# Softmax weights on the normalised tokens, ov applied in channels, in a ViT block on one core

### What does this kernel compute?

```python
# 64 images, 196 tokens each, 256 channels
h = patches @ W.T + b + pos                     # (64, 196, 256), patches of 768 pixels
n = layernorm(h)
scores = einsum('bsd,de,bte->bst', n, qk, n) / 16
attn = softmax(where(causal, scores, -inf))
h = h + einsum('bst,btd,de->bse', attn, n, ov)
n = layernorm(h)
prev = n shifted by one token
xr, xk = mu_r * n + (1 - mu_r) * prev, mu_k * n + (1 - mu_k) * prev
out = h + sigmoid(xr @ Wr.T) * (square(relu(xk @ Wk.T)) @ Wv.T)
```

### Which lines change?

The values stage and its two splits go. h is brought to token layout in two fp32r parts (hH, hL). The exps are divided by their row sums in place, and after their transpose they are scaled by 1/std of the key's token. Then `weighted` makes Z = h(tokens).T times the weights, with channels in partitions, Z is split, and `attention` applies ov to it in channels, so that the sum with h is a sum of two tiles in channel layout. h2 is turned to tokens only for its statistics, which are read from PSUM. The first half of the second LayerNorm (x2_scaled) moves from VectorE to GpSimd. hT has three buffers, rstdX two. The loop's body has 6 pairs in place of 2, and the orders of all engines in head, loop and tail are new.

```diff
-FROM, LOOPED, UNROLL = 5, 24, 2
+FROM, LOOPED, UNROLL = 5, 24, 6
...
 # TensorE
-            def values(a, i, last=None):
...
-                    for t in (2 * i, 2 * i + 1):
-                        ts = slice(t * TT, (t + 1) * TT)
-                        for c in range(DC):
-                            mm = three_pass(psB[0:TT, i, (t % 2) * D:(t % 2 + 1) * D],
-                                            (xnTH[:, c, ts], xnTL[:, c, ts]), (ovH[:, c, :], ovL[:, c, :]),
-                                            c == 0, c == DC - 1)
...
-            def attention(a, i, last=None):
...
-                    for q in range(2):
-                        for j in range(q + 1):
-                            b = slice((q + j) * TT, (q + j + 1) * TT)
-                            mm = three_pass(psA[0:TT, i, q * D:(q + 1) * D], (PTH[:, i, b], PTL[:, i, b]),
-                                            (VH[:, 2 * i + j, :], VL[:, 2 * i + j, :]), j == 0, j == q)
+            def weighted(a, i, last=None):
...
+                    for m in range(DC):
+                        e = slice(m * 128, (m + 1) * 128)
+                        for j in range(2):
+                            o = psB[:, i, m * T + j * TT:(m + 1) * T]
+                            keys = slice(0, T) if j == 0 else slice(T, 3 * TT)
+                            mm = three_pass(o, (hH[k][:, 2 * i + j, e], hL[k][:, 2 * i + j, e]),
+                                            (PTH[:, i, keys], PTL[:, i, keys]), j == 0, j == 1)
...
+            def attention(a, m, last=None):
...
+                    to_d(psA, m, (ovH, ovL), (ZH, ZL)).then_inc(s_o, 1)
...
-                        mm = pe.transpose(o, h2[a.side()][:, t, c * 128:(c + 1) * 128], ident[0:TT, 0:TT])
+                    turn(a, h2T[a.side()], psA, j).then_inc(s_y2, 1)
...
             def step(s):
-                embeds(s + 1, 1, range(3), ())
-                embeds(s + 1, 1, range(3, PC), ())
+                embeds(s + 2, 0, range(3), (0, 1))
+                project_kv(s + -3, 1)
                 attention(s + -1, 0)
                 attention(s + -1, 1)
-                project_r(s + -4, 0)
-                by_token(s + 1, 0)
-                project_r(s + -4, 1)
-                by_token(s + 1, 1)
-                project_q(s, 0)
-                project_q(s, 1)
-                values(s, 0)
-                values(s, 1)
-                project_kv(s + -4, 0)
-                scores(s, 0)
-                scores(s, 1)
-                project_kv(s + -4, 1)
-                turn_h2(s + -2, 0)
-                project_k(s + -3, 0)
-                turn_h2(s + -2, 1)
-                embeds(s + 2, 0, range(3), (0, 1))
-                turn_exp(s, 0)
                 embeds(s + 2, 0, range(3, PC), (2,))
-                project_k(s + -3, 1)
-                turn_exp(s, 1)
+                turn_h2(s + -1, 0)
+                embeds(s + 2, 1, range(3), ())
+                turn_h2(s + -1, 1)
+                turn_weights(s, 0)
+                embeds(s + 2, 1, range(3, PC), ())
+                turn_weights(s, 1)
+                project_k(s + -2, 0)
+                project_k(s + -2, 1)
+                by_token(s + 2, 0)
+                weighted(s, 0)
+                by_token(s + 2, 1)
+                project_q(s + 1, 0)
+                project_q(s + 1, 1)
+                weighted(s, 1)
+                project_r(s + -2, 0)
+                scores(s + 1, 0)
+                scores(s + 1, 1)
+                project_kv(s + -2, 0)
+                project_r(s + -2, 1)
...
 # ScalarE: values_high and h2T_copy go; new or changed:
+            def normed_weights(a, i):
+
+                if a.exists():
+                    act.wait_ge(s_inv, a.times(1, 1))
+                    for q in range(2):
+                        lo, hi = (0, TT) if q == 0 else (TT, 3 * TT)
+                        act.activation(P[:, i, lo:hi], P[:, i, lo:hi], ACT.Copy, scale=row_inv[:, q, i:i + 1]).then_inc(s_pn, 1)
...
+                    for j in range(2):
+                        lo, hi = (0, T) if j == 0 else (T, 3 * TT)
+                        mm = act.activation(PTH[:, i, lo:hi], psA[0:TT, i, lo:hi], ACT.Copy,
+                                            scale=rstdX[a.side()][:, 2 * i + j:2 * i + j + 1])
...
+                    copy(ZH[:, :, i * T:(i + 1) * T], psB[:, i, 0:PAIR].rearrange("p (m t) -> p m t", m=2)
+                         ).then_inc(s_zhi, 1)
...
 # VectorE: values_low and x2_scaled go, by_token_low and z_low come; second_h:
-                        dve.scalar_tensor_tensor(h2[k][:, t, :], psA[0:TT, i, q * D:(q + 1) * D],
-                                                 row_inv[:, q, i:i + 1], h[k][:, t, :], ALU.mult, ALU.add
-                                                 ).then_inc(s_h2, 1)
+                    dve.tensor_tensor(h2T[k][:, c, :], hT[a.third()][:, c, :], psA[:, c, 0:PAIR], ALU.add
+                                      ).then_inc(s_h2T, 1)
...
 # GpSimd
+            def x2_scaled(a, c):
...
+                    pool.tensor_tensor(by_image_block(by_image(prev_r[:, c, :])), by_image_block(by_image(h2T[k][:, c, :])),
+                                       row_y(a, 0), ALU.mult).then_inc(s_x2a, 1)
```

More of the change, by code:

```diff
@@ L48, in side, with third @@
         return self.off % 2
+    def third(self):
+        return self.off % 3
     def exists(self):
@@ L54, in late @@
 def late(a):
-    return a.base is None and a.off >= STEPS - 1
+    return a.base is None and a.off == STEPS - 1
 def shared(a, c):
@@ L128, in block_kernel @@
         var_eps = {v: sb(f"var_eps{v}", [TT, 4]) for v in "XY"}
-        rstdX = sb("rstdX", [TT, 4])
+        rstdX = [sb(f"rstdX{k}", [TT, 4]) for k in range(2)]
         rstdY_shift = sb("rstdY_shift", [TT, 2, 4])
@@ L350, in rstd_x @@
                 if a.exists():
+                    k = a.side()
                     pool.wait_ge(s_var["X"], a.times(1, 1))
[L352 to L356, removed]
+                    if due(a.times(2, -2)):
+                        pool.wait_ge(s_ptl, a.times(2, -2))
+                    if due((a + -2).times(8, 8 * k)):
+                        pool.wait_ge(s_line["X"][k], (a + -2).times(8, 8 * k))
+                    pool.tensor_tensor(rstdX[k][:], var_eps["X"][:], minus_half[:], ALU.pow).then_inc(s_rstd["X"], 1)
             def rstd_y(a):
@@ L368, in rstd_y @@
                     pool.tensor_tensor(shift, neg_mean[:], rstd, ALU.mult).then_inc(s_shift, 1)
+            def x2_scaled(a, c):
+                if a.exists() and not late(a):
+                    k = a.side()
+                    pool.wait_ge(s_row["Y"][k], a.times(8, 16 - 8 * k))
+                    pool.wait_ge(s_h2T, a.times(DC, c + 1))
+                    if due(a.times(DC, c - 1)):
+                        pool.wait_ge(s_xr, a.times(DC, c - 1))
+                    pool.tensor_tensor(by_image_block(by_image(prev_r[:, c, :])), by_image_block(by_image(h2T[k][:, c, :])),
+                                       row_y(a, 0), ALU.mult).then_inc(s_x2a, 1)
             def low(a, c, s_high, full, high, o, s_done):
@@ new lines, in head @@
+                q_high(p[0], 0); q_high(p[0], 1); patches(p[3], 1); by_token_high(p[1], 0); weight_high(3)
+                by_token_high(p[1], 1); load(p[4]); exps(p[0], 0, 0); exps(p[0], 0, 1); exps(p[0], 1, 0)
+                exps(p[0], 1, 1); patches(p[3], 2); normed_weights(p[0], 0); normed_weights(p[0], 1)
+                embedded(p[2], 0); turned_high(p[0], 0); turned_high(p[0], 1); xn_high(p[1], 0)
+                xn_high(p[1], 1); embedded(p[2], 1); weight_high(4); z_high(p[0], 0); patches(p[4], 0)
@@ new lines, in head @@
+                q_high(p[1], 0); q_high(p[1], 1); by_token_high(p[2], 0); z_high(p[0], 1); exps(p[1], 0, 0)
+                exps(p[1], 0, 1); exps(p[1], 1, 0); by_token_high(p[2], 1); exps(p[1], 1, 1); load(p[5])
+                normed_weights(p[1], 0); patches(p[4], 1); patches(p[4], 2); normed_weights(p[1], 1)
+                embedded(p[3], 0); turned_high(p[1], 0); turned_high(p[1], 1); xn_high(p[2], 0)
+                xn_high(p[2], 1); embedded(p[3], 1); patches(p[5], 0); patches(p[5], 1); patches(p[5], 2)
@@ new lines, in head @@
+                load(p[6]); q_high(p[2], 0); q_high(p[2], 1); z_high(p[1], 0); z_high(p[1], 1); exps(p[2], 0, 0)
+                exps(p[2], 0, 1); by_token_high(p[3], 0); previous_k(p[0], 0); previous_k(p[0], 1)
+                exps(p[2], 1, 0); exps(p[2], 1, 1); by_token_high(p[3], 1); previous_r(p[0], 0)
+                embedded(p[4], 0); previous_r(p[0], 1); xk_high(p[0], 0); xk_high(p[0], 1)
+                normed_weights(p[2], 0); normed_weights(p[2], 1); embedded(p[4], 1); turned_high(p[2], 0)
@@ new lines, in head @@
+                turned_high(p[2], 1); relu(p[0], 0); xn_high(p[3], 0); xr_high(p[0], 0); relu(p[0], 1)
+                xn_high(p[3], 1); z_high(p[2], 0); z_high(p[2], 1); xr_high(p[0], 1); square(p[0], 0)
```

(183 more changed lines are left out.)

652 lines of the change are left out of this document (263 added, 389 removed).

### What does the profiler show before the change?

The page is one execution under the profiler, slowest core; times in us unless marked ns, Lnnn a source line. Parts: engine busy times, 40 slices in busy tenths (PEclk is TensorE's granted clock), DMA queues, the critical chain, the costliest instruction groups (busy, mean ns, idle before and its releaser), DMA issues.

```text
span 803.4 us, 17873 instructions
## 1 busy us (share of the span) xinstructions
PE 788.9 (98%) x5552; PEld 774.3 (96%) x5552; DVE 692.8 (86%) x1789; ACT 572.1 (71%) x1321; POOL 413.3 (51%) x386
## 2 busy tenths in 40 slices
PE   8999999999999999999999999999999999999986
PEld 8899999999999999999999999999999999999976
DVE  4889998898888898888898888998888898888995
ACT  4756767766777766777766677767687767776775
POOL 2232455555565555565545565555554545554574
PEclk9999999999999999999999999999999999999999
DMA  8422333233341323432324331333423324221211
GB/s 285 132 81 81 92 112 56 88 83 108 110 109 39 99 84 110 110 96 50 105 80 110 110 84 56 97 93 110 110 72 68 101 89 110 50 51 12 80 43 60
DMA packets 28298, 72.63 MB, mean 90 GB/s; under 512 B 9712, under 2 KB 15984, under 8 KB 24304
## 3 DMA queue, kind: packets, MB, share of 16 engines
q1 hardware_dynamic: 21776, 34.08, 17.8%
q10 hardware_dynamic: 6496, 38.23, 14.6%
HBM read 59.30 MB, written 12.99 MB: 90 GB/s over the span
## 4 chain that ended last, share of the span: by engine, by line
PE 94%; DVE 3%; POOL 1%; issue 1%; DMA 1%; ACT 0%; DVEq 0%; ACTq 0%
PE psD L1036 14%; PE psD L1037 14%; PE psD L1038 14%; PE psA L1036 11%; PE psA L1037 11%; PE psA L1038 11%; PE psB L1038 4%; PE psB L1036 4%; PE psB L1037 4%; PE psB L1074 3%; PE psC L1157 2%; PE psB L1132 2%; DMA kk<-in_L_tok_W 1%; DVE psC L841 0%; DVE psC L853 0%
## 5 line engine op out<-in xcount | busy, mean ns | idle before, releaser
L1036 PE MATMUL psD<-patH,WpH 128*128 128x392 f32 x384 | 138.3, 360 | 1.6 <-DVE patL L704 1.6
L373 POOL TENSOR_TENSOR kkL<-kk,kkH 128x392 fp32r<-128x392 f32 x62 | 64.5, 1041 | 141.6 <-ACT kkH L430 141.6
L1038 PE MATMUL psD<-patH,WpL 128*128 128x392 f32 x384 | 130.6, 340 | 0.0
L1037 PE MATMUL psD<-patL,WpH 128*128 128x392 f32 x384 | 130.6, 340 | 0.0
L388 POOL TENSOR_TENSOR gate<-gate,h2T 128x392 f32<-128x392 f32 x62 | 80.9, 1307 | 48.6 <-DVE gate L884 48.5
L494 ACT ACTIVATE P<-P,neg_max 98x98 f32<-98x98 f32 (+1 forms) x128 | 52.2, 417 | 54.0 <-DVE patL L704 49.9
L342 POOL TENSOR_TENSOR patL<-pix,patH 128x784 fp32r<-128x784 f32 x32 | 60.6, 1893 | 51.5 <-ACT patH L430 51.5
L373 POOL TENSOR_TENSOR xkL<-xk,xkH 128x392 fp32r<-128x392 f32 x62 | 64.8, 1048 | 40.5 <-ACT xkH L430 40.5
L430 ACT ACTIVATE patH<-pix 128x784 fp32r<-128x784 f32 x96 | 76.3, 858 | 4.3 <-DMA pix<-in_x 4.3
L430 ACT ACTIVATE xnTH<-psB 128x392 fp32r<-128x392 f32 x64 | 31.9, 499 | 64.1 <-DVE psB L769 63.6
L1036 PEld LDWEIGHTS psD<-patH,WpH 128*128 128x128 f32 x384 | 72.2, 188 | 2.4 <-issue 1.7
(11 more groups left out here) (136 smaller groups left out, 2821.5 us busy)
## 6 DMA issues: line engine op xcount, KB each, us to landing
pix<-in_x ACTq DMA_DIRECT2D x30, 1176.0 KB, 6.1
rowY<-lineY SPq DMA_DIRECT2D x31, 392.0 KB, 4.0
out<-gate SPq DMA_DIRECT2D x31, 392.0 KB, 6.1
rowX<-lineX SPq DMA_DIRECT2D x31, 196.0 KB, 3.8
pix<-in_x SPq DMA_DIRECT2D x3, 392.0 KB, 5.0
pix<-in_x SPq DMA_DIRECT2D x1, 1176.0 KB, 5.2
lineX<-rstdX SPq DMA_DIRECT2D x31, 1.5 KB
lineY<-rstdY_shift SPq DMA_DIRECT2D x31, 3.1 KB
```

The source lines that it names most:

```text
L373: pool.tensor_tensor(o[:, c, :], full[:, c, :], high[:, c, :].bitcast(F32), ALU.subtract).then_inc(s_done, 1)
L1036: pe.matmul(o, lh, rh, start=first, stop=False)
L1037: pe.matmul(o, lh, rl, start=False, stop=False)
L1038: return pe.matmul(o, ll, rh, start=False, stop=last)
```

### How fast was the old version?

| what | value |
|---|---|
| median of the timed runs | 805.24 us |
| the profiled execution's own time | 804.96 us |
| its span | 803.4 us |
| TensorE matmul (PE) busy | 788.9 us (98%), 5552 instructions |
| TensorE weight load (PEld) busy | 774.3 us (96%) |
| VectorE (DVE) busy | 692.8 us (86%) |
| ScalarE (ACT) busy | 572.1 us (71%) |
| GpSimd (POOL) busy | 413.3 us (51%) |
| PE busy from 0 to 25 us, from 25 to 50 us | 21.40 us, 24.32 us |
| PE busy from 75 to 400 us | 325.00 of 325.00 us |
| PE busy from 400 to 700 us | 300.00 of 300.00 us, 2130 matmuls |
| PE busy from 753 to 778 us, from 778 to 804 us | 21.57 us, 18.63 us |
| granted TensorE clock | 0.999 of full speed |

### What happened to the run time?

Change in run time: +3.6%.

The kernel after the change took 834.63 us (median of 4 runs, 832.76 to 835.96) against 805.33 us before (4 runs): ratio 1.0362, 95% interval 1.0338 to 1.0386. It is 29.3 us slower, far above the range of the prediction.

What follows compares the result with a forecast made beforehand. The prediction took TensorE to bound the kernel. It put +0.1 us on each pair, about +3 us over 32 pairs, and -4 us on the ends, and gave 803.5 us, range 787 to 811 us.

Steps and rivals of the forecast that it cites:

- The cost of a pair: Loop, TensorE: 4.92 us of matmuls removed, 2.16, 2.7 and 0.15 us added, so +0.1 us per pair.
- the term of 2.7 us: Weighted stage: 24 matmuls per pair loading 128 columns, at 0.112 us each, add 2.7 us.
- Fewer columns gave nothing: Loop: about +3 us over 32 pairs, a draw, though fewer columns pass through TensorE.
- The prediction's rival: Weighted stage: short matmuls fixed at 0.088 us whatever is loaded, 0.5 us saved per pair, 788 us; no separate chance.
- The largest chance, 0.50: Whole kernel: chance 0.50 of being faster by over 0.2%, against 0.14 within 0.2% and 0.36 slower.
- Stalls in the loop from the shorter lags: Loop: few stalls expected, each chain having several us of slack, the second LayerNorm the tightest.
- The rival of 0.3 us of stalls per pair: Second half of the block: shorter lags stall 0.3 us per pair, giving 814 us; no separate chance.
- The ends: Head and tail, some 14 us of idle TensorE: could give or take about 5 us; -4 us taken.

### Why was the prediction wrong?

**The main cause, which had no term in the sum: the loop's body of 6 pairs.** The diff raised the body from 2 to 6 pairs, and the prediction only listed waits between engines as possible stalls. At each of three jumps back, TensorE started no work for 2.6 to 3.0 us and then ran 3.4 us at half clock (granted clock 0.50), 4.4 to 4.9 us per jump and 13.7 us in all. With the 24 pairs of the loop in one body and nothing else changed, the new kernel took 819.54 us in place of 834.63 us: 15.1 us of the 29.3 us. The profile puts the hole down to a VectorE subtraction, but without the jump the same matmul starts 0.5 us before that subtraction: TensorE's own jump is what is left. With a body of 6 alone, the old kernel went from 805.46 to 825.02 us. In one pass it took 804.94 us. A body of 2 pairs has 344 matmuls and 344 weight loads (the new kernel has 166 matmuls per pair, the old one 172), jumped back 11 times and showed no hole. A body of 6 has some 2000 instructions of these two kinds. The two queues that carry instructions moved 1.23 MB in the new kernel in place of 0.33 MB. For the old kernel they moved 1.30 MB with the body of 6, more than the 1.10 MB of all 24 pairs written out. These 22 more pairs add 0.77 MB to the 0.33 MB of the body of 2, 0.035 MB each; a body of 6 fetched once would come to some 0.47 MB by that, an estimate, and fetched on each of its four passes to 1.10 MB. So it was fetched again on every pass. The queues are not told apart by engine, and at which length between 2 and 6 pairs this begins was not measured.

The Trainium skill, page Runtime: NRT & Kernel Launch, section Instruction fetch mechanics, says that TensorE's instruction memory holds 2048 instructions, that fetching runs on in sequence by itself, and that a taken branch to a target outside the current window of two pages, of 256 instructions each, forces a fetch before the engine goes on. The runs agree that streaming on is free (804.94 us) and that jumps far back cost. They do not agree with a window of two pages: the old body of 2 pairs has 688 matmuls and loads, more than 512, and its 11 jumps cost nothing.

**The cost of a pair: right.** The prediction took TensorE as the limit and put the new pair at +0.1 us: 4.92 us of removed matmuls against 2.16 us for ov, 2.7 us for the weighted stage and 0.15 us for transposes. Measured, a pair takes 24.24 us away from the jumps, against 24.25 us before. The weighted stage takes 2.64 us (504.50 to 505.86 us and 508.46 to 509.74 us in the trace after), so the term of 2.7 us was right to 0.06 us. The forecast itself is not quite its sum: 805.24 + 3 - 4 is 804.2 us, and 803.5 us was given.

**Fewer columns gave nothing, as forecast.** The products of the new kernel stream 2520 columns fewer per pair (42 x 256 - 12 x 392 - 12 x 196 - 12 x 98). The gain went into the weight loads of the short matmuls: they load 128 columns and run at 0.107 to 0.113 us. With 98 columns loaded, which leaves 30 of every 128 channels of Z uncomputed, they ran at 0.088 us, the pace of the scores; a pair took 23.76 us, and the kernel 817.71 us, 16.9 us less. The prediction's rival, a pace of 0.088 us whatever is loaded, was false, but its price of 0.5 us per pair is what the narrower load gives back. The largest chance, 0.50, had still gone to a kernel faster by over 0.2%.

By the Trainium skill, page TensorE: Matmul & The Clock Gate, section LDWEIGHTS, a load takes its columns divided by 1.2, in ns, whatever the contraction. An estimate from that is 82 ns for 98 columns and 107 ns for 128. The 0.088 us and the 0.107 to 0.113 us measured here are close to it.

**Stalls in the loop from the shorter lags: right that there are few.** From 300 to 400 us TensorE is busy for all 100 us at full clock. The rival of 0.3 us of stalls per pair did not come about.

**The ends: wrong in sign.** The prediction took -4 us from the reordered head and tail; measured, they cost about 14 us more than before. With all jumps out of both kernels, the new one is still at 819.5 against 804.9 us. Their traces split this: TensorE is idle 21.6 against 14.5 us, of it 8.1 against 4.6 us in the first 75 us and 13.0 against 10.0 us after 700 us. It is busy 6.0 us longer, and the granted clock tells most of that: its mean over the span is 0.993 against 0.999, a loss of 816.2 x 0.007 = 5.7 us at most against 803.1 x 0.001 = 0.8 us. The new kernel's clock is 0.94 from 750 to 780 us and 0.87 from 780 to 806 us; the old one's is 1.00 until 780 us and 0.93 behind. In the head, TensorE waits 2.0 us for a low part of the normalised tokens, 1.2 us for that of q and 0.8 us for the row maxima, all from VectorE, waits that the old kernel does not have. In the tail, each pair's sum with h, transposes and statistics now come right behind each other on TensorE and VectorE, with fewer older pairs left to fill in. In the kernel without jumps TensorE waits 4.5 us for the sum with h and 2.5 us for the statistics behind 700 us. Putting the two halves of project_k of an older pair between them made it 830.1 us in place of 819.5 us, as its operand was not ready: TensorE waited 7.2 us for GpSimd's low part of xk. So the cause of these 14 us is read from waits and clocks and not taken away by any run; which order of the ends would give them back stays open.

### What carries over to other kernels?

Price a longer loop body as a change of its own, by a run of the old kernel with only the body's length changed. The instruction queues in the page hint at it: here they moved 0.33 MB where the jumps were free and 1.23 to 1.30 MB where they cost. They are no proof, as they moved 1.10 MB in the old kernel in one pass at no cost. A rotation of three buffers beside those of two here asked for a body of 6, and its jumps cost more than any term of the forecast; either keep the body short, or unroll it whole, which was free. Count loaded columns as well as streamed ones: here 196 columns streamed over 128 loaded went at the pace of the load. And a wait at a loop's edge may be put down to an engine that is not its cause: look whether the hole comes at each jump, and whether the work named is needed at all.

### What did the runs show of the hardware?

Behind a hole of 2.6 us in otherwise unbroken work TensorE ran at the lower clock (granted clock 0.50 from 291 to 294 us): the matmuls start 0.33 us apart in place of 0.18 us for 3.4 us. So this hole cost its own length and some 1.7 us more.

A jump back can stop VectorE as well: in the old kernel with a body of 6 pairs VectorE has a gap at each of the three jumps that nothing released, 17.2 us in all and 5.8 us the longest, beside TensorE's 3.6 to 4.4 us; in one pass VectorE has no such gap. With the body of 2 it has one at each of the 11 jumps, but only 3.8 us in all, 0.4 us the longest, and TensorE has none.

VectorE and GpSimd slow each other in some of their meetings. In the kernel before, from 400 to 500 us, the subtractions that make low parts took 1.0 us each (busy us, mean ns):

```profile
L373 POOL TENSOR_TENSOR xkL<-xk,xkH 128x392 fp32r<-128x392 f32 x8 | 8.3, 1033 | 2.7 <-ACT xkH L430 2.7
L704 DVE TENSOR_TENSOR patL<-pix,patH 128x784 fp32r<-128x784 f32 x8 | 7.8, 972 | 0.7 <-issue 0.7
```

The kernel after has the same shapes. Its timeline shows three meetings (start us, us):

```profile
287.48 1.62 POOL L406 TENSOR_TENSOR gate<-gate,h2T 128x392 f32<-128x392 f32 x1 [1.23 <-DVE gate L914]
288.15 1.79 DVE L736 TENSOR_TENSOR patL<-pix,patH 128x784 fp32r<-128x784 f32 x1
...
297.58 0.97 DVE L736 TENSOR_TENSOR patL<-pix,patH 128x784 fp32r<-128x784 f32 x1
297.83 1.60 POOL L391 TENSOR_TENSOR xkL<-xk,xkH 128x392 fp32r<-128x392 f32 x1 [1.13 <-ACT xkH L453]
...
299.82 0.86 DVE L804 TENSOR_TENSOR psD<-hT,rowX 128x392 f32<-128x392 f32 x1
299.96 2.41 POOL L391 TENSOR_TENSOR xkL<-xk,xkH 128x392 fp32r<-128x392 f32 x1 [0.52 <-ACT xkH L453]
```

Each time the one that starts second is slow: VectorE's subtraction takes 1.79 us behind GpSimd's sum and 0.97 us where it starts first, and GpSimd's takes 1.60 and 2.41 us in place of 1.03 us. In the loop this is hidden behind TensorE; what it costs in the tail was not measured. The Trainium skill, page SBUF — State Buffer, section SBUF: two separate sides, says that of a VectorE instruction with two SBUF inputs and a GpSimd instruction that reads SBUF, the one that starts first holds the shared ports for its whole instruction and blocks the other, which agrees.
